# Where in a 64-byte line the SBUF operands of the matmuls begin, in a two-layer kernel on one Trainium2 core

### Which function is being tuned?

```python
xn = _layernorm(x)
s = _L0_attn_ref(xn, Wq, Wk, Wv, Wo)        # 16 heads, nope 128 + rope 64, values 128
g = _silu(_L0_ffn_ref(xn, ...))             # quantized gate/up/down, hidden 704
x = x + s * g
xn = _layernorm(x)
s = _L1_attn_ref(xn, ...)                   # 16 heads of 16, rmsnorm on q and k
g = _silu(_L1_ffn_ref(xn, ...))             # 8 experts of 176, top 2, and a shared one of 352
x = x + s * g
```

### What was edited?

`Names.sb` allocates every buffer with its size rounded up to whole lines of 64 bytes (16 float32 elements), so that every buffer begins at a line if the first one does. With `shift=OFF` the buffer begins 4 elements (16 bytes) behind that, in a tensor rounded up to hold it. This is given to `hid` of the first stage, to `sk`, `kn`, `pt` and `ot` of the attention of layer 0, and to `sk`, `vp`, `ot` and `hid` of layer 1. No instruction is added, removed or reordered.

```diff
+LINE, OFF = 16, 4
...
-    def sb(self, name, shape, dt=F32):
-        return self.ctx.enter_context(self.nc.sbuf_tensor(self.prefix + name, shape, dt))
+    def sb(self, name, shape, dt=F32, shift=0):
+
+        size = math.prod(shape[1:])
+        whole = self.ctx.enter_context(self.nc.sbuf_tensor(self.prefix + name, [shape[0], -(-(size + shift) // LINE) * LINE], dt))
+        flat = whole[:, shift:shift + size]
+        if len(shape) == 2:
+            return flat
+        names = "abcdef"[:len(shape) - 1]
+        return flat.rearrange(f"p ({' '.join(names)}) -> p {' '.join(names)}", **dict(zip(names[1:], shape[2:])))
...
-        hid = n.sb("hid", [P, NHID, 2, STEP], F32R)
+        hid = n.sb("hid", [P, NHID, 2, STEP], F32R, shift=OFF)
...
-        sk = n_.sb("sk", [P, 2, HG, STEP], F32R)
+        sk = n_.sb("sk", [P, 2, HG, STEP], F32R, shift=OFF)
...
-        kn = n_.sb("kn", [P, 2, 2, STEP], F32R)
+        kn = n_.sb("kn", [P, 2, 2, STEP], F32R, shift=OFF)
...
-        pt = n_.sb("pt", [P, 2, 2, 512], F32R)
-        ot = n_.sb("ot", [P, 2, HG, STEP], F32R)
+        pt = n_.sb("pt", [P, 2, 2, 512], F32R, shift=OFF)
+        ot = n_.sb("ot", [P, 2, HG, STEP], F32R, shift=OFF)
...
-        zq, sk = n_.sb("zq", [P, NSTK, 2, SEQ], F32R), n_.sb("sk", [P, NSTK, SEQ], F32R)
+        zq, sk = n_.sb("zq", [P, NSTK, 2, SEQ], F32R), n_.sb("sk", [P, NSTK, SEQ], F32R, shift=OFF)
...
-        vp = n_.sb("vp", [P, TB, VG, VBLK], F32R)
+        vp = n_.sb("vp", [P, TB, VG, VBLK], F32R, shift=OFF)
...
-        ot = n_.sb("ot", [P, 2, VG, SEQ], F32R)
+        ot = n_.sb("ot", [P, 2, VG, SEQ], F32R, shift=OFF)
...
-        hid = n_.sb("hid", [P, NHID, 2, STEP], F32R)
+        hid = n_.sb("hid", [P, NHID, 2, STEP], F32R, shift=OFF)
```

### Where does the old version spend its time?

How to read it: one execution, slowest core, us unless ns; L and a number is a source line. 1 busy time by engine, 2 the same in 40 slices (tenths; PEclk the granted TensorE clock), 3 DMA queues, 4 the chain that set the end, 5 groups by cost and what they waited for, 6 DMA issues and landing times. The chain is left out here.

```text
span 1410.9 us, 25856 instructions
## 1 busy us (share of the span) xinstructions
PE 1370.6 (97%) x8950; PEld 1223.7 (87%) x8950; DVE 921.3 (65%) x1793; ACT 820.0 (58%) x2172; POOL 762.4 (54%) x757
## 2 busy tenths in 40 slices
PE   9999899999999999999999999899999999999997
PEld 7887798999899989998999898688889889889897
DVE  6655556565656565656665665677777878777764
ACT  5553444554544555445544544278787788777873
POOL 2651433454434454435545453477669677777764
PEclk9999999999999999999999999999999999999999
DMA  6995333334332343223423324244234242332432
GB/s 194 334 326 191 86 90 87 92 80 119 100 96 51 100 129 99 74 76 98 113 85 95 113 73 166 68 121 150 83 97 121 70 149 84 120 119 93 142 121 90
DMA packets 85681, 165.64 MB, mean 117 GB/s; under 512 B 16720, under 2 KB 27664, under 8 KB 83248
## 3 DMA queue, kind: packets, MB, share of 16 engines
q1 hardware_dynamic: 85552, 163.99, 38.0%
HBM read 99.90 MB, written 22.09 MB: 86 GB/s over the span
## 5 line engine op out<-in xcount | busy, mean ns | idle before, releaser
L765 POOL TENSOR_TENSOR a_pr<-a_pr,a_ri 128x512 f32<-128x512 f32 x128 | 133.5, 1043 | 302.5 <-DVE a_ri L945 302.2
L822 ACT ACTIVATE a_pr<-a_score,a_nb 128x256 f32<-128x256 f32 x256 | 119.2, 471 | 270.3 <-DVE a_nb L937 270.3
L1327 POOL TENSOR_TENSOR l_pr<-l_pr,l_ri 128x512 f32<-128x512 f32 x128 | 133.3, 1042 | 120.0 <-DVE l_ri L1704 119.1
L1455 ACT ACTIVATE l_pr<-l_score,l_nb 128x256 f32<-128x256 f32 x256 | 119.2, 471 | 81.6 <-DVE l_nb L1670 80.8
L55 PE MATMUL a_job<-s_xs,s_wh 128*128 128x512 f32 x384 | 154.9, 403 | 1.0 <-PEq L211 1.0
L56 PE MATMUL a_job<-s_xs,s_wh 128*128 128x512 f32 x384 | 151.4, 394 | 0.0
L57 PE MATMUL a_job<-s_xs,s_wl 128*128 128x512 f32 x384 | 151.0, 393 | 0.0
L937 DVE TENSOR_REDUCE a_nb<-a_score 128x2 f32<-128x512 f32 x128 | 88.5, 692 | 89.8 <-PE a_score L1016 89.8
L1670 DVE TENSOR_REDUCE l_nb<-l_score 128x2 f32<-128x512 f32 x128 | 87.6, 684 | 35.2 <-PE l_score L1810 34.5
L950 DVE TENSOR_TENSOR a_pt<-a_turn,a_pt 128x512 fp32r<-128x512 f32 x128 | 87.5, 684 | 24.2 <-ACT a_pt L830 24.2
L55 PE MATMUL l_job<-l_xs,s_wl 128*128 128x512 f32 x224 | 90.2, 403 | 3.0 <-DVE l_ga L1584 2.6
(11 more groups left out here) (257 smaller groups left out, 4790.7 us busy)
## 6 DMA issues: line engine op xcount, KB each, us to landing
s_wl<-wgu_scratch SPq DMA_DIRECT2D x56, 512.0 KB, 4.8
a_sk<-a_rotk SPq DMA_DIRECT2D x384, 64.0 KB, 2.0
a_sq<-a_rotq SPq DMA_DIRECT2D x256, 64.0 KB, 2.0
s_xs<-xn_scratch SPq DMA_DIRECT2D x14, 1024.0 KB, 5.6
l_wd<-wd_scratch SPq DMA_DIRECT2D x56, 256.0 KB, 2.7
a_raw<-in_w SPq DMA_DIRECT2D x30, 256.0 KB, 3.0
wgu_scratch<-f_split SPq DMA_DIRECT2D x14, 512.0 KB, 4.6
f_praw<-in_moe_w SPq DMA_DIRECT2D x14, 384.0 KB, 4.5
```

The lines of the kernel that those rows point to most:

```text
L765: pool.tensor_tensor(e, e, ri[:, n % 2, :].unsqueeze(2).broadcast_to([P, 2, SEQ]), ALU.mult)\
L822: i = act.activation(pr[:, n % 2, t, :], PS[n % 2][:, t * SEQ:(t + 1) * SEQ], ACT.Exp, bias=nb[:, n % 2, t:t + 1], accum_out=sm[:, n % 2, ...
L1327: pool.tensor_tensor(e, e, ri[:, n % 3, :].unsqueeze(2).broadcast_to([P, 2, SEQ]), ALU.mult)\
L1455: i = act.activation(pr[:, n % 3, t, :], PS[n % NPS][:, t * SEQ:(t + 1) * SEQ], ACT.Exp, bias=nb[:, n % 3, t:t + 1], accum_out=sm[:, n % 3 ...
```

### How fast was the old version?

| | |
|---|---|
| time, median of 3 runs | 1412.42 us (1411.79 to 1414.19) |
| profiled execution, span | 1410.9 us |
| TensorE busy | 1370.6 us, 97%, 8950 matmuls |
| its weight loads | 1223.7 us, 87% |
| VectorE / ScalarE / GpSimd busy | 65% / 58% / 54% |
| granted TensorE clock | 0.999 |
| DMA | 165.64 MB, mean 117 GB/s |

### What was predicted before the run?

TensorE was taken to bound both attention stages; 11.5 us from 512-column products and 10.4 us from 256-column ones made 22 us, less a tenth for waits 20 us. Predicted 1392 us, 1376 to 1407 in 8 cases of 10.

### Did it help?

The kernel needs nearly the same time, 0.24% less.

The changed kernel takes 1409.26 us (median of 15 runs, 1408.51 to 1410.85) against 1412.22 us for the kernel before in the same comparison: a ratio of 0.9976, 95% interval 0.9969 to 0.9983. It is faster by 3.0 us; 20 were forecast. The profiled execution has a span of 1407.1 us at a granted clock of 0.998 (before: 1410.9 us).

What follows compares the result with a forecast made beforehand.

Steps and rivals of the forecast that it cites:

- TensorE bounds the kernel; a shorter step shortens it.: Both attention stages: TensorE is busy 731.6 of 736 us and 438.3 of 450 us; the other engines have slack.
- Differences between records are differences between steps.: Matmul records: a 512-column one shows 0.39 us for a step of about 0.23, holding a fixed tail of about 160 ns.
- The buffers lie packed, wh 40 and the others 8 bytes into a line.: SBUF layout: rank, bias and half_bias (32, 48, 24 bytes) put wh and wl at 40, xs, f_w and attention buffers at 8.
- A 256-column product is quicker with operands at different places; 10.4 us.: First scores (1280), their values (768), down projection (672), last scores (256): about 3.5 ns gained each, 10.4 us.
- A 512-column product is quicker with both operands at the same place in a line; 11.5 us.: Attention stages: 2304 products of 512 columns gain 5 ns each, 11.5 us; read from records of 394 against 389 ns.
- The change brings these states everywhere, so nothing is lost.: All buffers: same place for 512-column operands, different places for 256-column ones; together 22 us, a tenth perhaps lost to last-stage waits.

### Why was the prediction wrong?

The forecast was a gain of 20 us (1392, range 1376 to 1407); the kernel took 1409.3 us against 1412.2, a gain of 3.0. The sign held, the size did not. The cause of the measured outcome: the 256-column products of scores, values and down projection became quicker (about 6 us by their steps, some 4 of them by the shift of 16 bytes); the 512-column ones, which were to give half of the gain, stayed as slow as they were, since `wh` and `wl` moved from one slow distance to `xs` (32 bytes) to another (128 bytes); and the new places slowed the output jobs of layer 0 by 1.5 us and other kinds by fractions of one.

- **TensorE bounds the kernel; a shorter step shortens it.** Right. The steps of all matmuls add up to 3.8 us less, the spans of the two profiled executions differ by 3.8 us, and no new wait appeared: the steps over 260 ns add up to 100.0 us before and 100.8 after.
- **Differences between records are differences between steps.** Right. With TensorE alone, the record of a 512-column product shows 389 ns for a step of 226.7 and 395 for one of 232.5, that of a 256-column one 283 ns for 120.0 and 276 for 113.3.
- **The buffers lie packed, wh 40 and the others 8 bytes into a line.** Wrong in its numbers. In this kernel every buffer starts at a multiple of 32 bytes, so they lay at 32 and 0. The difference of 32 was the one assumed, and nothing came of this error.
- **A 256-column product is quicker with operands at different places; 10.4 us.** Right in sign, too large. With TensorE alone and equal starts the step is 120.0 ns, with 16 bytes between them 118.7 on one pair of buffers, and 113.3 at the addresses of the scores in the changed kernel, where they take 118.2. The 2976 products gained about 6 us, 2.0 ns each and not 3.5. For the scores of layer 0 it is shown that the shift does it: with whole lines and no shift their records stay at 283 ns, and the kernel takes 1413.95 us. Over the four kinds the shift is worth about 4 us; the other 2 us are there without it and are no more than the scatter of such sums. The rule read from the rows is not right either: the output jobs had their operands at different places in a line before and after, and still became slower.
- **A 512-column product is quicker with both operands at the same place in a line; 11.5 us.** This is the step that failed, and it gave nothing: the projections of layer 0 sum to 366.6 us of steps before and 366.7 after, the gate and up products of layer 1 to 170.0 and 170.4. It was read from one pair of groups, 394 against 389 ns. The fast group had its operands at the same place modulo 256 bytes (64 and 64), which I took for the same place modulo 64. The change put `wh` at 192 and `xs` at 64: both at a line, and 128 bytes apart. TensorE alone takes 232.5 ns at that distance and 233.3 at the 32 bytes of before, but 226.7 at 0. The projections of layer 0 stayed at 232.6 ns. With an unused 128-byte buffer ahead of `xs` as the only addition to the changed kernel, the distance is 0, they take 228.6 ns, and the kernel takes 1403.63 us. Inside the kernel the clearest sign is the one long stretch of 48 projections: 233.3 ns before; 231.7 in the changed kernel, with both operands at a line and 128 bytes apart; 226.7 with an unused 32-byte buffer ahead of `xs` in the kernel before, which puts both at 96, away from a line and at distance 0.
- **The change brings these states everywhere, so nothing is lost.** Wrong for two kinds that were already well placed. In the first stage `w` moved from 64 to 0 while `xs` stayed at 64: 227.5 to 230.0 ns. The output jobs went from 120.2 to 122.2 ns each, 1.5 us together, and whole lines without the shift already cost them that.

The Trainium skill, in "TensorE: Matmul & The Clock Gate", section "Step-by-step: what each phase is for", says that TensorE has two SBUF read ports, and that loading the next weights does not steal read bandwidth from the running matmul. By that rule, the two operands' relative addresses would not matter. The measurement differs: with TensorE alone the step of a 256-column product lies between 113.3 and 123.0 ns by those addresses. That the two reads collide somewhere in SBUF is my inference from this; no run shows where.

The kernel does not get all that its addresses give to TensorE alone. With the unused 128 bytes the gate and up products of layer 1 still took 231.2 ns, and with the unused 32 bytes in the kernel before the projections took 231.8 on average, where TensorE alone at the same addresses takes 226.7. For the projections the trace shows why: the 226.7 ns come only after some matmuls of the same kind in a row. In a stretch of 48 they come after five, with VectorE busy for 5.3 of 6.5 us and DMA at 155 GB/s beside it; the other stretches have 6 or 12, and those of 6 took 232.5 ns. TensorE alone shows such a start too (233, 236, 224, 231, 236, 228, 233, 230 ns, then 227). The gate and up products of layer 1 come in stretches of 3 to 12 as well, which would fit, but no run lengthened them.

Three things stay open. It is not shown why some pairs are fast from the first steps and others not, nor why the scores of the changed kernel take 118.2 ns where TensorE alone takes 113.3: that pattern is fast from its third matmul on, but in the kernel a stretch mixes two pairs of buffers, and no run tried that. And the addresses matter beyond their value modulo 256, or the order of tiles does: the same two starts took 231.1 ns in one arrangement and 233.4 in another at 512 columns, 113.3 and 118.5 at 256.

### What carries over to other kernels?

In a kernel that TensorE bounds with a weight load for each matmul, the start address of one operand against the other is worth some per cent of a step (8 of 231 ns at 512 columns, 10 of 118 at 256, between the slowest pair and the fastest), and a rule for it has to be measured over 256 bytes, in steps of 16, for each width of product and before it is applied to a whole allocator. Measure it with the kernel's own tiles, high and low parts, and in stretches as short as the kernel's. Any change of a buffer's size moves all that lies behind it, so compare the steps of each kind of matmul after every change of the layout: a lucky place is as easily lost as won. Confirm in the kernel too, since a fast place measured alone may come through only in part, and look at a long stretch and at short ones apart.

### What did the runs show of the hardware?

- With a weight load for each matmul, the step depends on both operands' start addresses, with nothing else running: 226.6 to 234.8 ns at 512 columns, 113.3 to 123.0 ns at 256. With weights at a multiple of 32 bytes, equal starts are a fast case at 512 columns (226.7) and a slow one at 256 (120.0).
- The pattern over the distance repeats after 256 bytes (512 columns: 226.8 at 256, 232.5 at 384 as at 128). Weights that begin 16 bytes beyond a multiple of 32 follow another pattern than those that begin at one.
- A pair of places can need several matmuls in a row before it is fast: at 512 columns and a distance of 256 bytes eight steps of 224 to 236 ns came before the 227s with TensorE alone, and in the kernel with the 32-byte gap four of 228 to 236 ns before a steady 226.7.
- The fastest 256-column steps (113.3 ns, at distances of 112 and 192 bytes and at the addresses of the scores) were reached with TensorE alone; in the kernel those scores took 118.2.
- VectorE and ScalarE copying from and to SBUF beside it changed none of the settled steps by more than 0.3 ns.
